# The residual sums at the end of both FFNs move from DVE to PE

## What was changed

PE adds x and both accumulators of each batch in PSUM (`quad`). x comes in through the identity, and each tile of an accumulator through a tile of `diag`, which holds `gate_sum` on its diagonal; ScalarE writes the 16 tiles of `diag` after the second expert's GELUs. After the first FFN DVE takes the statistics from PSUM, ScalarE copies the sums to `xres`, and the buffers of the attention's first products move (`qv_ps`). After the second FFN ScalarE copies batches 0 and 2 to `xres` and DVE batches 1 and 3. The readback's order is another too. Signals that both FFNs used one semaphore each for now share one (waits for 1 become waits for k + 1).

```diff
-                sp.wait_ge(f["acc0"], acc_done(EXPERTS // 2))
-                for b in range(BATCHES):
-                    read_back(0, b)
-                sp.wait_ge(f["acc1"], acc_done(EXPERTS // 2))
-                for b in range(BATCHES):
-                    read_back(1, b)
+                sp.wait_ge(f["acc0"], acc_done(EXPERTS // 2))
+                read_back(0, 0)
+                read_back(0, 1)
+                sp.wait_ge(f["acc1"], acc_done(EXPERTS // 2))
+                read_back(1, 0)
+                read_back(1, 1)
+                for b in (2, 3):
+                    read_back(0, b)
+                    read_back(1, b)
...
# PE, at the end of ffn_pe(k), behind the last fc2
+                def add_acc(par, b):
+                    pe.wait_ge(s_back[par][b], 16 * (k + 1))
+                    for t in range(TPB):
+                        g = b * TPB + t
+                        ins = nc.tensor.matmul(quad[:, b, t * C:(t + 1) * C], diag[:, g, :], acc_sb[:, par, g, :],
+                                               start=False, stop=par == 1 and t == TPB - 1, skip_group_check=True)
+                    if par:
+                        ins.then_inc(f["sum_ps"], 1)
+
+                pe.wait_ge(f["hid"], 2 * EXPERTS)
+                for b in range(BATCHES):
+                    nc.tensor.matmul(quad[:, b, :], ident, xres[:, b * TPB:(b + 1) * TPB, :],
+                                     start=True, stop=False, skip_group_check=True)
+                pe.wait_ge(f["diag"], k + 1)
+                add_acc(0, 0)
+                add_acc(0, 1)
+                add_acc(1, 0)
+                add_acc(1, 1)
+                for b in (2, 3):
+                    add_acc(0, b)
+                    add_acc(1, b)
...
# ScalarE, in ffn_act(k), after the GELUs of expert e
+                    if e == 1:
+                        act.wait_ge(f["gate"], k + 1)
+                        for g in range(TILES):
+                            ins = nc.scalar.activation(diag[:, g, :], ident, ACT.Copy, scale=gate_sum[:, g:g + 1])
+                        ins.then_inc(f["diag"], 1)
...
# ScalarE, after the first FFN
+            def copy_x(b):
+                act.wait_ge(a_stat, b + 1)
+                nc.scalar.activation(xres[:, b * TPB:(b + 1) * TPB, :],
+                                     quad[:, b, :].rearrange("p (t c) -> p t c", c=C), ACT.Copy).then_inc(a_x, 1)
+
             nc.scalar.preload_act_table(ACT.Sin)
+            copy_x(0)
+            copy_x(1)
+            act.wait_ge(a_x, 2)
             act.wait_ge(a_shift, 1)
             normalise_odd(0, a_normed_act)
             normalise_odd(1, a_normed_act)
...
+                if half == 0:
+                    copy_x(2)
+                    copy_x(3)
...
                     if b == 0:
+                        act.wait_ge(a_x, 4)
                         act.wait_ge(a_shift, 2)
                         normalise_odd(2, a_normed_act)
                         normalise_odd(3, a_normed_act)
...
# ScalarE, after the second FFN
             ffn_act(1)
+            for b in (0, 2):
+                act.wait_ge(ffn[1]["sum_ps"], b + 1)
+                nc.scalar.activation(xres[:, b * TPB:(b + 1) * TPB, :],
+                                     quad[:, b, :].rearrange("p (t c) -> p t c", c=C), ACT.Copy).then_inc(s_res[b % 2], 1)
...
# DVE, after the first FFN
-            residual_ahead(0, (0, 1))
             for half in range(2):
                 for b in (2 * half, 2 * half + 1):
-                    residual(0, b)
-                    token_stats(b)
+                    dve.wait_ge(ffn[0]["sum_ps"], b + 1)
+                    for t in range(TPB):
+                        ins = nc.vector.bn_stats(stats[:, b * TPB + t, :], quad[:, b, t * C:(t + 1) * C])
+                    ins.then_inc(a_stat, 1)
+                    dve.wait_ge(a_stat, b + 1)
+                    for g in range(b * TPB, (b + 1) * TPB):
+                        chain.mark(nc.vector.bn_aggr(mv[:, g, :], stats[:, g, :]))
                 inverse_root(half_tiles(half), 1.0, LN_EPS, a_shift)
+                dve.wait_ge(a_x, 2 * half + 2)
                 normalise_even(half, a_normed)
-                if half == 0:
-                    residual_ahead(0, (2, 3))
...
# DVE, after the second FFN
             ffn_dve(1)
-            residual_ahead(1, range(BATCHES))
-            for b in range(BATCHES):
-                residual(1, b)
+            for b in (1, 3):
+                dve.wait_ge(ffn[1]["sum_ps"], b + 1)
+                nc.vector.tensor_copy(xres[:, b * TPB:(b + 1) * TPB, :],
+                                      quad[:, b, :].rearrange("p (t c) -> p t c", c=C)).then_inc(s_res[b % 2], 1)
...
# PE, attention
-                    pe.wait_ge(a_qv, b + 1)
+                    pe.wait_ge(a_qv, max(b + 1, 2))
```

More of the change, by code:

```diff
@@ L87, in constant_tables @@
     return f, i
+ONCE = ("root", "centred", "exp", "token_rec", "prob", "prob_et", "odd", "wide_pool",
+        "wide_dve", "prob_ps", "prob_t", "low_ps", "cnt", "cnt_ps", "pcnt", "pcnt_ps",
+        "gates", "gsum_ps", "owner", "token_act", "gate", "diag")
 class Chain:
@@ L202, in build @@
         acc_sb = sb("acc_sb", [P, 2, TILES, C])
+        diag = sb("diag", [P, TILES, P])
         attn_w_sb = sb("attn_w_sb", [P, 2 * C])
@@ L235, in build @@
         z_halves = [quad[:, 2:4, 0:HALF], pair[:, 0:2, 0:HALF]]
-        qv_ps = [(pair[:, 0, :], pair[:, 1, :]), (quad[:, 2, :], quad[:, 3, :])]
+        qv_ps = [(pair[:, 0, :], pair[:, 1, :]), (quad[:, 0, :], quad[:, 1, :]),
+                 (pair[:, 0, :], pair[:, 1, :]), (quad[:, 2, :], quad[:, 3, :])]
         s_const = sem("s_const")
@@ L303, in build @@
             "acc1": "Pool: the same of odd experts",
-            "res": "DVE: a batch of the residual stream is complete",
-        }
-        ffn = [{n: sem(f"s{k}_{n}") for n in ffn_signals} for k in range(2)]
+            "gate": "DVE: half the inverse of each token's sum of gates",
+            "diag": "ACT: the same on the diagonals of `diag`",
+            "sum_ps": "PE: x and both accumulators of a batch are added, in PSUM",
+        }
+        once = {n: sem(f"s_{n}") for n in ONCE}
+        ffn = [{n: once[n] if n in once else sem(f"s{k}_{n}") for n in ffn_signals} for k in range(2)]
+        a_stat = sem("a_stat")
+        a_x = sem("a_x")
+        s_res = [sem(f"s_res{n}") for n in range(2)]
         a_shift = sem("a_shift")
@@ L369, in _ @@
                     tiles = slice(half * TILES // 2, (half + 1) * TILES // 2)
-                    sp.wait_ge(f["prob"], 1)
+                    sp.wait_ge(f["prob"], k + 1)
                     sp.wait_ge(f["normed"], half + 1)
@@ L396, in _ @@
                 tiles = slice(b * TPB, (b + 1) * TPB)
-                sp.wait_ge(ffn[1]["res"], b + 1)
+                sp.wait_ge(s_res[b % 2], b // 2 + 1)
                 sp.dma_start(out_tiles[:, tiles, :], xres[:, tiles, :]).then_inc(s_out, 16)
@@ L443, in wide_and_normed @@
                 f = ffn[k]
-                pool.wait_ge(f["prob"], 1)
+                pool.wait_ge(f["prob"], k + 1)
                 nc.gpsimd.tensor_copy(prob_wide[:, TPB:2 * TPB, :, :],
@@ L447, in wide_and_normed @@
                                       .to_broadcast([P, TPB, EXPERTS, SEGS])).then_inc(f["wide_pool"], 1)
-                pool.wait_ge(f["token_rec"], 1)
-                pool.wait_ge(f["exp"], 1)
+                pool.wait_ge(f["token_rec"], k + 1)
+                pool.wait_ge(f["exp"], k + 1)
                 nc.gpsimd.tensor_tensor(
@@ L453, in wide_and_normed @@
                     ALU.mult).then_inc(f["prob_et"], 1)
-                pool.wait_ge(f["root"], 1)
+                pool.wait_ge(f["root"], k + 1)
                 for half in range(2):
@@ L516, in ffn_act @@
                         nc.scalar.activation(tok_t[:, b, :], bank[b % 2][:, :], ACT.Copy).then_inc(f["raw_t"], 1)
-                act.wait_ge(f["centred"], 1)
+                act.wait_ge(f["centred"], k + 1)
                 nc.scalar.activation(expd[:, :, :], logits[:, :, :], ACT.Exp).then_inc(f["exp"], 1)
@@ L520, in ffn_act @@
                     if b:
-                        act.wait_ge(f["odd"], 1)
+                        act.wait_ge(f["odd"], k + 1)
                         src = prob_odd[:, 0:TPB, :].bitcast(F32)
                     else:
-                        act.wait_ge(f["prob"], 1)
+                        act.wait_ge(f["prob"], k + 1)
                         src = normed[:, 0:TPB, C:ROW]
@@ L538, in ffn_act @@
                         bias=cand_neg[:, 0:1], scale=SIGN_SCALE, accum_out=sign_sum[:, :]).then_inc(f["signed"], 1)
-                act.wait_ge(f["prob_ps"], 1)
+                act.wait_ge(f["prob_ps"], k + 1)
                 nc.scalar.activation(prob_t[:, :], bank[0][:, 0:P], ACT.Copy).then_inc(f["prob_t"], 1)
@@ L587, in _ @@
                     act.wait_ge(a_qv_ps, b + 1)
```

(49 more changed lines are left out.)

## The computation

```python
def ffn(x, ...):                                  # 8 experts, cap = 2048 / 8 = 256 tokens each
    ...
    probs = softmax(xn @ router_w.T + router_b)
    gates, idx = top_k(probs.T, cap)              # each expert picks its tokens
    ye = ...                                      # fc1, gelu, fc2 on the picked tokens
    weighted = (ye * gates[..., None]).reshape(-1, h)
    out = zeros((T, h)).at[idx.reshape(-1)].add(weighted)
    gate_sums = zeros((T, 1)).at[idx.reshape(-1)].add(gates.reshape(-1, 1))
    return out / maximum(gate_sums, 1e-9)

x = x + 0.5 * ffn(layernorm(x), ...)
x = x + attn(layernorm(x), ...)
x = x + 0.5 * ffn(layernorm(x), ...)
return x
```

## Baseline

| | |
|---|---|
| median of 3 runs | 345.61 us |
| profiled execution, its time / its span | 346.5 us / 344.7 us |
| busy share of the span | PE 63%, DVE 61%, ACT 44%, POOL 34% |
| PEclk in 40 slices of 8.6 us | 9995555899955599999999999999665555999755 |
| L856 DVE, 64 adds of 128x128 | 17.9 us busy, 347 ns each |
| idle of DVE just before them | 26.1 us, 25.7 of it until DMA acc_sb<-acc |
| readback DMA acc_sb<-acc | 16 of 256 KB, median 4.2 us from issue to landing |
| chain that ended last | PE 50%, DVE 23%, DMA 9%, POOL 7% |

### Profiler output for the unedited kernel

One profiled execution on the slowest core, in us unless ns is written; L12 is line 12 of the kernel. 1 busy time (PEld: TensorE's weight loads), 2 busy tenths in 40 slices (PEclk: granted clock), 3 DMA queues, 4 the chain that ended last, 5 costly groups with the idle time before them and its releaser, 6 DMA issues.

```text
span 344.7 us, 5409 instructions
## 1 busy us (share of the span) xinstructions
PE 217.6 (63%) x1746; PEld 166.8 (48%) x1746; DVE 210.6 (61%) x744; ACT 151.5 (44%) x341; POOL 116.2 (34%) x124
## 2 busy tenths in 40 slices
PE   0840134999500668999999999998740217999100
PEld 0840023899400334666666666666730115999000
DVE  4559773234225954888888888889658781333155
ACT  1035322443300367777777787773246231443000
POOL 2289707778840000000000000000087027778810
PEclk9995555899955599999999999999665555999755
DMA  7883952213463000000000000000003002223367
GB/s 188 277 370 128 343 208 52 58 51 36 36 146 122 0 1 2 2 0 2 2 2 0 2 2 2 0 2 2 1 0 130 0 9 57 59 46 35 36 156 224
DMA packets 14934, 24.02 MB, mean 70 GB/s; under 512 B 3008, under 2 KB 8896, under 8 KB 14400
## 3 DMA queue, kind: packets, MB, share of 16 engines
q1 hardware_dynamic: 9600, 15.20, 13.4%
q0 software_dynamic: 5312, 8.52, 11.4%
HBM read 14.15 MB, written 9.57 MB: 69 GB/s over the span
## 4 chain that ended last, share of the span: by engine, by line
PE 50%; DVE 23%; DMA 9%; POOL 7%; issue 6%; ACT 3%; SPq 1%; POOLq 1%; DVEq 0%
PE quad L1087 7%; POOL acc L481 7%; PE quad L1134 6%; PE bank L1190 6%; PE quad L1173 5%; PE pair L1173 5%; PE pair L1101 5%; DVE compared L725 5%; PE quad L1137 4%; DMA acc<-y_gated,token_i 4%; PE pair L1001 4%; DVE xres L856 3%; PE quad L1034 2%; DMA acc_sb<-acc 2%; DMA tok_t<-in_x_t 2%
## 5 line engine op out<-in xcount | busy, mean ns | idle before, releaser
L445 POOL COPY prob_wide<-normed 128x512 f32<-128x512 f32 x2 | 1.3, 662 | 154.4 <-DVE normed L701 154.4
L481 POOL DMA_INDIRECT acc<-y_gated,token_i x32 | 45.2, 1414 | 9.8 <-issue 9.1
L558 ACT ACTIVATE hidden<-quad,weights 128x256 f32<-128x256 f32 x64 | 26.9, 471 | 42.8 <-PE quad L1087 42.5
L469 POOL DMA_INDIRECT taken<-rows,token_i x32 | 30.5, 954 | 36.9 <-DVE token_i L816 27.7
L1087 PE MATMUL quad<-taken_t,weights 128*128 128x256 f32 x128 | 35.1, 422 | 1.6 <-DVE taken_t L827 1.3
L856 DVE SCALAR_TENSOR_TENSOR xres<-acc_sb,gate_sum,xres 128x128 f32<-128x128 f32 x64 | 17.9, 347 | 26.1 <-DMA acc_sb<-acc 25.7
L1101 PEld LDWEIGHTS pair<-weights,hidden 128*128 128x128 f32 x256 | 30.8, 192 | 0.7
L1101 PE MATMUL pair<-weights,hidden 128*128 128x128 f32 x256 | 30.8, 275 | 0.0
L835 DVE TENSOR_TENSOR y_sum<-pair,fc_bias 128x256 f32<-128x256 f32 x16 | 6.8, 425 | 38.0 <-PE pair L1101 38.0
L1087 PEld LDWEIGHTS quad<-taken_t,weights 128*128 128x128 f32 x128 | 25.8, 213 | 6.6 <-DVE taken_t L827 3.2
L911 DVE SCALAR_TENSOR_TENSOR frac<-turns,phase 128x256 f32<-128x256 f32 x36 | 15.3, 425 | 17.6 <-ACT turns L574 17.2
(11 more groups left out here) (169 smaller groups left out, 441.5 us busy)
## 6 DMA issues: line engine op xcount, KB each, us to landing
weights<-in_blob SPq DMA_DIRECT2D x8, 514.0 KB, 8.5
acc<-acc_sb POOLq DMA_DIRECT2D x4, 1024.0 KB, 7.5
acc_sb<-acc SPq DMA_DIRECT2D x16, 256.0 KB, 4.2
rows<-normed SPq DMA_DIRECT2D x4, 544.0 KB, 2.7
xres<-in_x SPq DMA_DIRECT2D x4, 256.0 KB, 4.1
tok_t<-in_x_t SPq DMA_DIRECT2D x4, 256.0 KB, 6.1
out<-xres SPq DMA_DIRECT2D x4, 256.0 KB, 2.3
fc_bias<-in_fc_b SPq DMA_DIRECT2D x1, 512.0 KB, 5.4
```

The source lines that it names most:

```text
L469: nc.gpsimd.indirect_dma_start(out=taken[:, e, c, :], out_offset=None, in_=rows_dram[k], in_offset=bass.IndirectOffsetOnAxis(ap=token_i[:, ...
L481: nc.gpsimd.indirect_dma_start(out=acc_dram[k][e % 2], out_offset=bass.IndirectOffsetOnAxis(ap=token_i[:, n:n + 1], axis=0), in_=y_gated[: ...
L558: ins = nc.scalar.activation(hidden[:, e % 2, ft, :], quad[:, 2 * (e % 2) + half, t * CAP:(t + 1) * CAP], ACT.Gelu, bias=weights[:, e, FF ...
```

## On the chip

The kernel now needs 1.5% less time.

The changed kernel takes 341.06 us in the median (340.51 to 341.52, 4 runs), beside 346.0 us for the kernel before in the same comparison: a ratio of 0.9845 with a 95% interval of 0.9802 to 0.9889. The medians alone give 0.986.

A forecast was written before the change was run, and what follows sets the result against it. Where the change acts, the kernel was taken to wait for the odd accumulator, then for DVE alone. From 345.6 us, 4.3 won at the first end and 3.5 lost at the last gave 344.8 us, range 341.5 to 349.2.

The forecast's parts named there:

- The path holds 6.8 us of DVE's adds at the first end, and PE puts 2.5 us back: From first landing to second half's normalising: 24 DVE adds, 6.8 us, go to PE, whose unhidden sums cost 2.5; 4.3 won.
- The two sums that I had priced at half clock: First end: PE's sum of batch 0 takes 1.9 us, and batch 1's outlasts the statistics by 0.6 us.
- PE idle and its clock at 0.5 up to the second normalising: First end, 107.2 to 124.58 us: PE does nothing there, so half clock is assumed, 1.9 us a batch.
- ScalarE's copies of x: First end: these copies fit beside the path, so they take nothing from the 4.3 us won.
- The odd accumulator lands when it did: Both ends: the kernel waits for this accumulator; the sum has no term for a changed landing time.
- The last end loses 4.0 us, and 3.5 was taken: After the last landing: six PE sums, about 8 us, plus a 0.7 us copy replace DVE's 4.67 us.
- The two early sums, for which 0.5 us was taken off: Last end: PE sums done before the landing may warm PE, so the loss is taken as 3.5 us, not 4.0.
- The diagonal tiles cost ScalarE 5 to 6 us and hide: After the second expert's GELUs: 16 tiles eat ScalarE's idle 2.0 us and PE's slack; scatters with some 2 us hide the rest.

## Review

### Why the prediction was wrong

**What made the kernel faster.** The first end. The sums are those of x and of the two accumulators that the scatters of the FFN's results fill and SyncE reads back; the landing is the moment when the first batch of the odd accumulator has been read. There the sums left DVE, which was the only engine on the path from this landing to the second half's normalising; PE did them beside it, and the second half was normalised 11.3 us after the landing instead of 17.35 us: 6.0 us won, 0.6 of it given back on the way to the attention's first matmul on `waves`, the sines that ScalarE computes there. On top of that came 2.0 us because the last scatter landed sooner. The last end lost 1.5 us net. With the last end put back to DVE and to the old order of reads the kernel took 338.84 us beside 347.34 us for the kernel before (ratio 0.9725), and the changed kernel 341.06 us beside 346.0 us (ratio 0.9845); with the new order of reads alone, and all sums still on DVE, it took 344.77 us beside 347.34 us; with all sums on PE and the old order of reads, 343.65 us beside the same 347.34 us (ratio 0.9884).

**The path holds 6.8 us of DVE's adds at the first end, and PE puts 2.5 us back: mechanism right, the 2.5 us mis-sized.** In the changed kernel 17.35 - 11.31 = 6.0 us were won there, so PE put back 0.8 us and not 2.5. The two sums that I had priced at half clock ran at full clock from 104 us on. With PE at half clock for part of the sums (the kernel with the old order of reads) 5.6 us were won, so it put back 1.3 us even then. The prediction also had PE idle and its clock at 0.5 up to the second normalising. PE worked from 115.3 us on, on the first half (busy for 7.7 of the 9.3 us left), and was at full clock from 121.5 us on; that did no harm, as its sums end ahead of this work in the changed kernel. ScalarE's copies of x did stay beside the path, but its new order, q and v of batch 1 behind the second normalising, costs: from that normalising to the attention's first matmul on `waves` it is 9.7 us instead of 9.1, which the prediction had at nothing.

**The odd accumulator lands when it did: this step failed, and it was never written down as one.** I took the landing as a fixed point of both ends, a term of nothing in the sum, though the change moves four reads of 256 KB from ahead of it to behind it, two at each end. I counted what the moved reads cost (PE has six sums left instead of four) and not what they free. In six kernels with twelve such landings the last scatter took 4.1 to 4.4 us where two reads were issued around its own issue and 5.9 to 6.4 us where four were, whichever engine added. With the reads behind it the landing comes 2.0 us sooner at the first end and 2.2 us at the last, 4.3 us together (rounded after adding). The sum was 0.8 us faster and the two traces differ by 5.9 us: of the 5.1 us between them the landings are 4.3 and the first end's size 1.7, less 0.6 for the way to `waves` and 0.3 for the last end. The Trainium skill says in DMA: Bandwidth & Descriptors, under the section on queues, rings and completion order, that each DMA engine goes round the queues it has work for, a packet at a time; the traces agree so far as the scatter (the queue of GpSimd's DMAs) took 2 us longer with four reads of SyncE's queue beside it than with two, and no run here shows the single turns.

**The last end loses 4.0 us, and 3.5 was taken: right for the stretch behind the landing, 3.8 us.** It grew from 7.4 to 11.2 us. PE's clock stayed at 0.5 until 332 us, about the middle of the 48 late passes (327.6 to 335.4 us), and was 0.98 between 332 and 334 us, as forecast. The two early sums, for which 0.5 us was taken off, did not raise it. With the earlier landing counted, the whole end lost 1.5 us: 18.7 us from the last scatter's issue instead of 17.2.

**The diagonal tiles cost ScalarE 5 to 6 us and hide: right in that they hide.** ScalarE wrote the 16 tiles in 4.77 us after the second expert's GELUs, and from the first gather to the last scatter's issue the second FFN took 45.8 us with them and 45.9 us without.

**What stays open.** The kernel with all sums on PE and the old reads has a ratio of 0.9884 (0.986 to 0.9907), the changed one 0.9845 (0.9802 to 0.9889), taken in another comparison. The intervals overlap, so what the order of reads adds on top of PE's sums is shown by the stretches of the traces (30.9 us against 28.6 us from the last scatter's issue to the first matmul on `waves`, 19.9 against 18.7 us at the last end), not by the times alone. Nor do the stretches account for all of a time: in the kernel with the old reads both ends together gain 2.4 us on those of the kernel before, and its ratio stands for 4.0 us. The kernel before has a trace only from the first comparison, so where the rest lies is open. Why four reads slow the scatter, by their number or by their bytes, wasn't tried either.

### What to carry to other kernels

List every transfer that a change moves past a landing on the path, and ask what else used the DMA engines at that time: two more reads of 256 KB beside the last scatter cost it 2 us. Work handed from the one busy engine to an idle one paid here where other work of the first follows (statistics and normalising), and lost where nothing does, ahead of the kernel's last store, because there PE needed 7.75 us for what had taken DVE 4.67 us. So price each place by itself: one place gave 6.0 us and the other took 3.8 us behind the landing, and the kernel that changes only the first end has the lowest median of those tried (338.84 us, ratio 0.9725).

### What the runs showed of the hardware that was not expected

How soon PE's clock rises after it starts work differed widely between like stretches. The windows of the changed kernel, whose first sums began at 100.57 us (stretch, its length, busy us and instructions of PE, PEld, DVE, ACT and POOL, PEclk, DMA share, GB/s):

```profile
101.00:103.00 2.00, 2.00 (x11) 2.00 (x11) 0.00 (x0) 0.00 (x0) 0.00 (x0) 0.50 0.16 32
103.00:105.00 2.00, 1.01 (x8) 0.82 (x6) 0.00 (x0) 0.00 (x0) 0.00 (x0) 0.90 0.87 257
```

The kernel whose last end was undone does the same sums from 101.46 us on:

```profile
107.00:109.00 2.00, 2.00 (x11) 2.00 (x11) 1.14 (x8) 0.24 (x1) 0.00 (x0) 0.50 0.77 277
109.00:111.00 2.00, 2.00 (x18) 2.00 (x17) 1.53 (x12) 0.89 (x2) 0.00 (x0) 0.86 0.02 7
```

PE's instructions are the same up to here, and yet in one the clock is up some 3 us after the start, in the other some 8 us, with a gap of 0.5 us in PE's work on the way. With the old order of reads it rose about 105 us, PE had a gap of 1.9 us, and it fell back to half while PE was already at the late sums:

```profile
107.00:109.00 2.00, 1.68 (x12) 1.68 (x13) 0.48 (x3) 0.00 (x0) 0.00 (x0) 0.87 0.83 315
109.00:111.00 2.00, 2.00 (x12) 2.00 (x11) 1.62 (x11) 0.60 (x1) 0.00 (x0) 0.50 0.05 10
```

So the 48 late passes took 5.75 us, 7.44 us and 7.29 us in these three, and a forecast of such a stretch should be a range of some 2 us. The Trainium skill says in TensorE: Matmul & The Clock Gate, Part 1, that the clock is low by default and activity releases it, and that the number of slow matmuls varies from run to run of one kernel; these rows agree in that the rise came 3 and 8 us after the start. They are of different kernels, one execution of each, so how much one kernel varies isn't shown, and why the clock fell while PE worked stays open.
